# Gated graph steps: turned chunks in the gate banks, first sums begun tile by tile, and one meeting of the engines between stages

### What is the reference?

```python
def _L2_gnn_ref(prop_state, A, in_W, in_b, out_W, out_b, r_W, r_b, z_W, z_b, h_W, h_b, ...):
    Af = A.astype(prop_state.dtype); AfT = Af.T
    state = prop_state
    for _ in range(5):
        s_in, s_out = state @ in_W.T + in_b, state @ out_W.T + out_b
        a_in, a_out = Af @ s_in, AfT @ s_out
        a = jnp.concatenate([a_in, a_out, state], axis=-1)
        r, z = jax.nn.sigmoid(a @ r_W.T + r_b), jax.nn.sigmoid(a @ z_W.T + z_b)
        joined = jnp.concatenate([a_in, a_out, r * state], axis=-1)
        h_hat = jnp.tanh(joined @ h_W.T + h_b)
        state = (1.0 - z) * state + z * h_hat
    return jnp.tanh(state @ o1_W.T + o1_b) @ o2_W.T + o2_b

h = jnp.maximum(_layernorm(x), 0.0)
x = x + _L2_gnn_ref(h, adj, ...)      # the third of four such layers
```

### Which lines change?

Between stages, the second meeting is taken away. Semaphores get fixed numbers in one of four ranges of 32. A stage that ends only leaves its range marked as used; the next stage's `block()` has GpSimd clear the used ranges ahead of its own block. A last clearing and meeting stands at the program's end. Branches of the program carry the list of used ranges along each arm.

In the gated steps, all three chunks are turned in gate banks (`gate[0]`, `gate[1]` for the first two, `gate[2]`, `gate[3]` for the last), with semaphores of their own (`turn_mm`, `turn_hi`, `turn_lo`), so the two `sums` banks serve sums alone. The next step's sums are begun in pieces: tiles 0 and 1 of the first sum ahead of the last chunk's products with the reset state, tiles 2 to 7 after them, tiles 0 to 3 of the second sum ahead of the last chunk's transposes, and its tiles 4 to 7 behind them. Each piece waits for the turned chunk it reads. The first two gate products of the last chunk wait until the first chunk's halves are out of their banks, and the transposes wait until the sigmoids have read the gate banks.

```diff
     def block(self):
-        self.ctx.callback(self.clear)
+        self.ctx.callback(self.leave)
+        for r in Scope.used:
+            self.nc.gpsimd.sem_clear(range(self.FIRST + self.SIZE * r, self.FIRST + self.SIZE * (r + 1)))
+        Scope.used = []
         return self.ctx.enter_context(self.nc.Block())
-    def clear(self):
-        self.nc.clear_and_free_semaphores(self.sems)
-        self.nc.all_engine_barrier()
+    def leave(self):
+        for sem in self.sems:
+            self.nc.release_semaphore(sem)
+        Scope.busy.remove(self.range)
+        Scope.used.append(self.range)
...
-            return (sums[number[("turn", c, q)] % 2], sums_mm) if c < 2 else (gate[q], last_mm)
+            return gate[q if c < 2 else 2 + q]
...
-            def begin(step, m):
-                pe.wait_ge(sums_lo, U * step + 2)
-                sum_tiles(0, m, range(8))
+            def begin(step, m, tiles):
+                if tiles[0] == 0:
+                    pe.wait_ge(sums_lo, U * step + m + 1)
+                pe.wait_ge(turn_lo, 6 * step + 2 * (tiles[-1] // 4) + 2)
+                sum_tiles(0, m, tiles)
...
                 for m in range(6):
                     pe.wait_ge(gate_out, 6 * G + m + 1)
+                    if c == 2 and m < 2 and not last:
+                        pe.wait_ge(turn_lo, 6 + turns(step, 0, m))
                     mm = products(gate[m], m, range(M), pair, w, True, False)
...
-                    if m == 3 and turn_last_chunk:
+                    if m == 3 and c > 0 and not last:
                         turn(step, c - 1)
+                if c == 2 and not last:
+                    begin(step + 1, 0, range(0, 2))
                 pe.wait_ge(rs_lo, G + 1)
...
                 for q in range(2):
-                    bank, ok = turn_bank(c, q)
-                    if c < 2:
-                        pe.wait_ge(sums_lo, U * step + number[("turn", c, q)] + 1)
+                    bank = turn_bank(c, q)
+                    pe.wait_ge(gate_out, 6 * (3 * step + min(c + 2, 3)) + (q if c < 2 else 2 + q) + 1)
...
                 if not last:
-                    begin(step + 1, 0)
+                    begin(step + 1, 0, range(2, 4))
+                    begin(step + 1, 0, range(4, 8))
+                    begin(step + 1, 1, range(0, 4))
                     turn(step, 2)
-                    begin(step + 1, 1)
+                    begin(step + 1, 1, range(4, 8))
```

More of the change, by code:

```diff
@@ L24 @@
 class Scope:
+    FIRST, SIZE, RANGES = 124, 32, 4
+    busy, used = [], []
     def __init__(self, nc, ctx, tag):
-        self.nc, self.ctx, self.tag, self.sems = nc, ctx, tag, []
+        self.nc, self.ctx, self.tag, self.sems, self.range = nc, ctx, tag, [], None
     def sb(self, name, shape, dt, side=None):
@@ L36, in sem, with clear_all, __init__, second @@
     def sem(self, name):
-        self.sems.append(self.nc.alloc_semaphore(f"{self.tag}_{name}"))
+        if self.range is None:
+            self.range = min(r for r in range(self.RANGES) if r not in Scope.busy + Scope.used)
+            Scope.busy.append(self.range)
+        assert len(self.sems) < self.SIZE
+        number = self.FIRST + self.SIZE * self.range + len(self.sems)
+        self.sems.append(self.nc.alloc_semaphore(f"{self.tag}_{name}", num=number))
         return self.sems[-1]
     def block(self):
-        self.ctx.callback(self.clear)
+        self.ctx.callback(self.leave)
+        for r in Scope.used:
+            self.nc.gpsimd.sem_clear(range(self.FIRST + self.SIZE * r, self.FIRST + self.SIZE * (r + 1)))
+        Scope.used = []
         return self.ctx.enter_context(self.nc.Block())
-    def clear(self):
-        self.nc.clear_and_free_semaphores(self.sems)
-        self.nc.all_engine_barrier()
+    def leave(self):
[3 more added lines that the diff above has]
+        Scope.used.append(self.range)
+    @staticmethod
+    def clear_all(nc):
+        for r in Scope.used:
+            nc.gpsimd.sem_clear(range(Scope.FIRST + Scope.SIZE * r, Scope.FIRST + Scope.SIZE * (r + 1)))
+        Scope.used = []
+        nc.all_engine_barrier()
+class Branches:
+    def __init__(self):
+        self.before = list(Scope.used)
+    def second(self):
+        self.left, Scope.used = Scope.used, self.before
+    def join(self):
+        Scope.used = sorted(set(Scope.used + self.left))
 class Chain:
@@ L312, in by_partition, with fetch @@
     return dram.rearrange("(k p) o -> p k o", p=128)
-def fetch(block, s, loads):
+def fetch(block, loads, fetched):
     @block.sync
@@ L319, in _ @@
         if loads:
-            fetched = s.sem("fetched")
             for buffer, source in loads:
@@ L330, in layernorm_relu @@
         b = layernorm_buffers(s, [s.ps(f"tp{i}", [128, 512], F32) for i in range(3)])
+        fetched = s.sem("fetched")
         block = s.block()
-        fetch(block, s, loads)
+        fetch(block, loads, fetched)
         layernorm_programs(g, b, block)
@@ L420, in cosine_attention @@
             so.sem(k) for k in ("rows_ok", "rows_turned", "kept_wide", "kept"))
-        outer.callback(so.clear)
+        outer.callback(so.leave)
         open_front(nc, g, d["x"], d["adj"], wT, by_partition(d["L0_WT"]), adj, wh, nsq)
         long = nc.values_load(g.near[0:1, 0:1], min_val=0, max_val=1)
+        branches = Branches()
         with nc.If(long == 1):
@@ L426, in cosine_attention @@
         with nc.Else():
+            branches.second()
             rest_of_graph(nc, g, adj)
@@ L429, in cosine_attention @@
                          early[:, 0:2 * NP].rearrange("p (e i) -> p e i", i=NP), early[:, 2 * NP:3 * NP])
+        branches.join()
 PT_RING = 5
@@ L2188, in gated_steps @@
         rs_ok, rs_hi, rs_lo, upd, new_ok = (s.sem(k) for k in ("rs_ok", "rs_hi", "rs_lo", "upd", "new_ok"))
-        last_mm, last_hi, last_lo = (s.sem(k) for k in ("last_mm", "last_hi", "last_lo"))
+        turn_mm, turn_hi, turn_lo = (s.sem(k) for k in ("turn_mm", "turn_hi", "turn_lo"))
         biased, part_ok = s.sem("biased"), s.sem("part_ok")
         block = s.block()
-        uses = [("sum", c, m) for c in range(3) for m in range(M)]
-        uses += [("turn", c, q) for c in range(2) for q in range(2)]
+        uses = [(c, m) for c in range(3) for m in range(M)]
         U = len(uses)
@@ L2200, in turn_bank, with turns @@
         def turn_bank(c, q):
-            return (sums[number[("turn", c, q)] % 2], sums_mm) if c < 2 else (gate[q], last_mm)
+            return gate[q if c < 2 else 2 + q]
+        def turns(step, c, q):
+            return 6 * step + 2 * c + q + 1
         def each_step(eng, whole):
@@ L2216, in _ @@
             pool.sem_inc(h_mm, 2)
-            pool.sem_inc(last_lo, 2)
+            pool.sem_inc(turn_lo, 6)
         @block.tensor
@@ L2226, in sum_tiles @@
                     for p in range(2):
-                        mm = pe.matmul(sums[number[("sum", c, m)] % 2][:, 0:w], nm[p][:, t, f * 128:(f + 1) * 128],
+                        mm = pe.matmul(sums[number[c, m] % 2][:, 0:w], nm[p][:, t, f * 128:(f + 1) * 128],
                                        adj[:, t, a:a + w], start=t + p == 0, stop=t == NT - 1 and p == 1)
                 return mm
-            def begin(step, m):
-                pe.wait_ge(sums_lo, U * step + 2)
-                sum_tiles(0, m, range(8))
+            def begin(step, m, tiles):
[3 more added lines that the diff above has]
+                sum_tiles(0, m, tiles)
             def add_up(step, c):
                 for m in range(M):
-                    n = number[("sum", c, m)]
+                    n = number[c, m]
                     if n < 2:
-                        pe.wait_ge(last_lo, 2 * step + 2)
+                        pe.wait_ge(turn_lo, 6 * step + 6)
                         mm = sum_tiles(c, m, range(8, NT))
@@ L2256, in products, with gates @@
                 return mm
-            def gates(step, c, turn_last_chunk):
+            def gates(step, c, last):
                 a, w = CHV[c]
@@ L2264, in gates @@
                 rpair = [(rs[0][:, k, 0:w], rs[1][:, k, 0:w]) for k in range(2)]
-                pe.wait_ge(sums_lo, U * step + number[("sum", c, M - 1)] + 3)
+                pe.wait_ge(sums_lo, U * step + number[c, M - 1] + 3)
                 pe.wait_ge(st_lo, G + 1)
@@ L2291, in turn @@
                                               g.hT[:, f, t * 128:(t + 1) * 128], g.ident[:, :])
-                    mm.then_inc(ok, 1)
+                    mm.then_inc(turn_mm, 1)
             def whole(step, last):
@@ L2296, in whole @@
                 add_up(step, 1)
-                gates(step, 0, False)
+                gates(step, 0, last)
                 add_up(step, 2)
-                gates(step, 1, not last)
-                gates(step, 2, not last)
+                gates(step, 1, last)
+                gates(step, 2, last)
                 if not last:
-                    begin(step + 1, 0)
+                    begin(step + 1, 0, range(2, 4))
```

(20 more changed lines are left out.)

### What did one profiled run look like?

The page is one execution under the profiler, slowest core; times in us unless marked ns, Lnnn a source line. Parts: engine busy times, 40 slices in busy tenths (PEclk is TensorE's granted clock), DMA queues, the critical chain, the costliest instruction groups (busy, mean ns, idle before and its releaser), DMA issues. The chain is left out here.

```text
span 1171.0 us, 20094 instructions
## 1 busy us (share of the span) xinstructions
PE 979.5 (84%) x7735; PEld 689.4 (59%) x7735; DVE 743.1 (63%) x1234; ACT 503.6 (43%) x873; POOL 253.2 (22%) x192
## 2 busy tenths in 40 slices
PE   5679955799998687979799899998999967469883
PEld 4558822699997555837545455454554535268883
DVE  4666466898986647737415645356463537599964
ACT  5653234667663644553323333233332324444532
POOL 1000001688883000020000000000000020168870
PEclk9889987899999798979889999999999989779997
DMA  8000010000000100050000000000000000000001
GB/s 299 9 1 1 1 38 0 1 1 0 0 1 2 29 1 1 1 154 9 1 1 1 0 0 0 0 0 1 0 0 0 1 15 6 1 2 1 0 3 49
DMA packets 14634, 18.45 MB, mean 16 GB/s; under 512 B 4346, under 2 KB 12434, under 8 KB 14556
## 3 DMA queue, kind: packets, MB, share of 16 engines
q1 hardware_dynamic: 14284, 17.20, 4.4%
q10 hardware_dynamic: 272, 0.26, 0.1%
HBM read 16.07 MB, written 1.39 MB: 15 GB/s over the span
## 5 line engine op out<-in xcount | busy, mean ns | idle before, releaser
L1305 DVE SCALAR_TENSOR_TENSOR gat8h_neg<-gat8h_row,gat_hj,g_AT 128x586 f16<-128x586 f32 (+1 forms) x176 | 146.8, 914 | 20.3 <-PE gat8h_ag L1161 15.6
L1152 PE MATMUL gat8h_ag<-gat8h_vv,gat8h_neg 128*128 128x260 f16 x792 | 146.1, 276 | 10.3 <-ACT gat8h_vv L1253 10.3
L1154 PE MATMUL gat8h_ag<-gat8h_vv,g_AT 128*128 128x130 f16 x792 | 141.2, 221 | 0.0
L2227 PE MATMUL steps_sums<-g_AT,ggnns_nm 128*128 128x512 f16 (+1 forms) x660 | 131.7, 359 | 9.6 <-DVE ggnns_nm L2452 6.8
L2254 PE MATMUL steps_gate<-steps_uv,ggnns_gw 128*128 128x512 f16 (+1 forms) x540 | 115.1, 354 | 0.0
L1532 DVE SCALAR_TENSOR_TENSOR gat3h_neg<-gat3h_row,gat_hj,g_AT 128x1354 f16<-128x1354 f32 x72 | 110.7, 1617 | 6.1 <-ACT gat3h_copied L1491 5.6
L1395 PE MATMUL gat3h_ag<-gat3h_vv,gat3h_neg 128*128 128x132 f16 x968 | 94.2, 224 | 20.5 <-DVE gat3h_neg L1532 9.0
L2227 PEld LDWEIGHTS steps_sums<-g_AT,ggnns_nm 128*128 128x128 f16 x660 | 64.4, 99 | 74.6 <-DVE ggnns_nm L2452 8.1
L1395 PEld LDWEIGHTS gat3h_ag<-gat3h_vv,gat3h_neg 128*128 128x128 f16 x968 | 89.7, 99 | 25.2 <-DVE gat3h_neg L1532 11.0
L1396 PE MATMUL gat3h_ag<-gat3h_vv,g_AT 128*128 128x66 f16 x968 | 93.3, 195 | 0.0
L1152 PEld LDWEIGHTS gat8h_ag<-gat8h_vv,gat8h_neg 128*128 128x128 f16 x792 | 77.6, 98 | 23.3 <-DVE gat8h_neg L1305 10.6
(11 more groups left out here) (414 smaller groups left out, 2023.4 us busy)
## 6 DMA issues: line engine op xcount, KB each, us to landing
cos_space<-in_adj_dram SPq DMA_DIRECT2D x6, 677.0 KB, 16.0
cos_early<-in_adj_dram SPq DMA_DIRECT2D x4, 677.0 KB, 10.8
out_dram<-g_x SPq DMA_DIRECT2D x5, 256.0 KB
g_x<-in_x_dram SPq DMA_DIRECT2D x2, 512.0 KB, 5.1
l_mw<-in_L_lin_dram SPq DMA_DIRECT2D x2, 512.0 KB, 4.0
pre_wst<-in_r_WT_dram SPq DMA_DIRECT2D x1, 768.0 KB, 6.7
pre_wst<-in_z_WT_dram SPq DMA_DIRECT2D x1, 768.0 KB, 8.5
pre_wst<-in_h_WT_dram SPq DMA_DIRECT2D x1, 768.0 KB, 9.6
```

The source lines that it names most:

```text
L1152: pe.matmul(out[:, 0:4 * V1], neg[c][:, t, off:off + 128], vv[e][:, t, 0:4, :], start=t == 0, stop=False)
L1154: pe.matmul(out[:, 2 * V1:4 * V1], g.AT[:, t, i * 128:(i + 1) * 128], vv[e][:, t, 4:6, :], start=False, stop=False)
L1305: dve.scalar_tensor_tensor(out=neg[c][:, t, 0:valid[c]], in0=line(c), scalar=hj[:, t, bass.ds(h, 1)], in1=g.AT[:, t, starts[c]:starts[c] + ...
L2227: mm = pe.matmul(sums[number[("sum", c, m)] % 2][:, 0:w], nm[p][:, t, f * 128:(f + 1) * 128], adj[:, t, a:a + w], start=t + p == 0, stop=t ...
```

### How fast was the old version?

| what | value |
|---|---|
| median of three runs | 1174.36 us |
| profiled execution | 1172.78 us |
| its span in the trace | 1171.0 us |
| TensorE matmul, busy | 979.5 us (84%) |
| VectorE, busy | 743.1 us (63%) |
| ScalarE, busy | 503.6 us (43%) |
| gated steps, from about 586 us, one step from 742 to 815 us | TensorE busy 69.74 of 73.00 us, granted clock 1.00 |

### What was expected?

TensorE was taken to set the pace in the gated steps, with all engines standing in the second meetings. The sum was 1174.4 - 7.1 (four turns) - 6.4 (16 meetings) = 1160.9 us, predicted as 1161 us, range 1156 to 1167.

### What happened to the run time?

Change in run time: -1.0%.

The changed kernel takes 1160.47 us (median of five runs, 1159.05 to 1165.55), beside 1175.32 us for the kernel before: a ratio of 0.9897, interval 0.9873 to 0.9921, or 12 us less (9 to 15); the medians alone lie 14.9 us apart. Its five runs fall into two groups, three at 1159.1 to 1160.5 us and two at 1165.3 and 1165.6 us, the two at a mean granted clock of 0.917 and 0.918 instead of 0.922 to 0.927. The profiled execution of after took 1159.05 us.

The account below looks back on a forecast made before the run.

Parts of the forecast that it names:

- the first term: Gated steps: 1.8 us less at each of four turns between steps, 7.1 us in all.
- the second: Stage boundaries: 16 of 17 second meetings go at 0.4 us each, 6.4 us in all.
- Eight matmuls fewer behind the transposes: Turns of the gated steps: 20 matmuls instead of 28 behind the transposes, whose moment stays; 1.8 us less each.
- That the stage's gain is the kernel's gain: Gated steps: their 7.1 us over four turns was taken off the kernel's 1174.4 us in full.
- The order needs the banks: Gated steps: sums fill waits, 0.9 us before reset products and 1.8 us before transposes; order and banks not separated.
- The meetings, 16 x 0.4 us: Stage boundaries: 16 second meetings removed at 0.4 us each, the last of 17 kept; 6.4 us less.
- GpSimd's clearing mostly unseen: Start of the next stage: GpSimd's clearing moves there and mostly does not show; no size given.
- All meetings on the path: Stage boundaries: all 6.4 us of removed meetings count, because every engine stands in them.
- The slower way: Gated steps: late-drained gate banks cost 1.3 us at each of four turns, saved meetings return; 1179.6 us, slower 0.02.

### Why was the prediction right, and where its terms were off?

The time forecast was 1161 us and 1160.5 us was measured. The main cause is idle time taken out at two places: TensorE's waits at the four turns between gated steps, and the second meeting of all engines between stages. The new steps alone made the kernel 4.3 us faster (2.5 to 6.1), the new end of a stage alone 9.3 us (5.7 to 12.7). In the traces the steps became 6.5 us and the boundaries between stages 8.4 us shorter. The forecast had 7.1 and 6.4 us: its sum held, but the first term was too large and the second too small. That the times agree within 1 us is luck: the two misses offset each other in part, a part of the second is no work of the change (below), the clock moved the first MLP by 3.1 us one way and the second MLP with the prelude behind it by 3.1 us the other, and the changed kernel's own five runs spread over 6.5 us.

**Eight matmuls fewer behind the transposes: right.** The prediction said that VectorE's chain fixes the moment of a turn's last transposes, so that only matmuls moved ahead of them count, 8 x 0.222 = 1.8 us a turn. The trace has 20 matmuls in 4.48 us where 28 took 6.21 us. With all eight tiles of the second sum put behind the transposes again, and everything else of the change kept, the kernel took 1170.2 us and the gain in the steps was gone: a turn that kept its clock cost 1.74 us more, and a step took 72.90 us. A step became 1.55 us shorter, not 1.8, since the transposes start 0.13 us behind the new state instead of 0.05 us and the rest of the step lost another 0.1 us. Over four turns and the rest of the stage this came to 6.5 us where 7.1 us were forecast.

**That the stage's gain is the kernel's gain: not borne out.** With the new steps alone the kernel gained 4.3 us (2.5 to 6.1), less than the stage's 6.5 us, and than the 7.8 us that its own profile shows for the stage. In the profiles of the three kernels that have the new steps, the second MLP and the attention prelude behind the steps took 62.4 to 64.2 us; in the three with the old steps 61.1 to 61.6 us. But it was 62.3 us too in the kernel with the second sum behind the transposes, whose steps are longer than before. The granted clock was 0.76 and 0.79 in two stretches there after the change, 0.85 and 0.90 before it: TensorE stays longer at the lower of its two levels (1.2 of 2.4 GHz). But with the new steps alone the cosine stage, ahead of them, also took 2.7 us longer at a lower clock, so a part of this is one execution against another. How much the steps cause was not settled.

**The order needs the banks: in part.** The prediction gave the gain to filled waits and moved matmuls together. The old kernel with four tiles of the second sum moved ahead, and nothing else, took 71.82 us a step beside 72.71 before and 71.16 after: a little over half of the gain is order alone. The gate banks without the moved second sum gave nothing, 72.90 us a step at an undisturbed clock; both are needed for the whole. The wait of 1.69 us for the second chunk's rows cannot be used there, as the turned chunk occupies the bank that the first sum needs; with the old banks it stayed in every turn.

**The meetings, 16 x 0.4 us: too small.** At an ordinary boundary the size was right: 0.40 us on average at fourteen of them. But behind the cosine stage, where two meetings were forecast to give 0.8 us, 2.87 us went: 2.05 us for the meetings, and 0.82 us because VectorE happened to stand for a shorter time behind a branch. Coming out of the branch, VectorE reached the second meeting there 3.5 us after ScalarE, and ScalarE's 1.28 us table load had to wait for both. With one meeting put back at each end of a stage the kernel took 1165.7 us, VectorE was late at the meeting again (its drain at 153.0 us beside ScalarE's at 150.2) and 6.8 of the 8.4 us at the boundaries returned; of the other 1.6 us 0.8 are again VectorE's shorter stand, and 0.8 are left for the clearing. On branches the Trainium skill says, in "Runtime: NRT & Kernel Launch", Instruction fetch mechanics, that a taken branch whose target is not at hand makes the engine stand until the code has come. The trace agrees so far as VectorE stood 2.84 us behind its branch after the change, and 3.66 us before it, for nothing that the profile names; no row ties the stand to a fetch. Beside this the first MLP took 47.6 us after the change and 50.7 us before, at a clock of 1.00 and 0.93 in its second half. Without the second meetings it took 47.6 to 48.0 us in all three profiles, with them 50.3 to 50.7 us in three and 48.0 us in a fourth, so it is open whether the meetings have a part in it.

**GpSimd's clearing mostly unseen: right, but for one place.** It delays GpSimd's first memset in one stage by some 0.2 us behind the other engines, and nobody waits for it there. At the start of the gated steps TensorE does wait: its first sum needs the last of GpSimd's five semaphore increments behind the clearing, and starts 0.93 us after the stage before, where it was 0.83 us before the change and 0.53 us with the old steps and the new end of a stage. **All meetings on the path: not quite.** Behind the first attention's heads VectorE, which has a branch to take there, is idle for 3.22 us with the meeting and for 3.54 us without it.

**The slower way**, gate banks that come free late, did not occur: the new waits on them are 1.4 us in all, and the reset products, which are next, do not wait at all in four of their five steps.

### What carries over to other kernels?

Where an engine waits at the turn of a loop for a chain on another engine, count the work that stands behind the wait's end and move of it as much ahead as fits; the waits in front of it are worth filling only because that lets more be moved. A meeting costs its own few tenths of a microsecond and, where one engine comes late, everything that the others could have begun meanwhile: look at each engine's arrival, not at the meeting's length. And read a gain of a few microseconds in the stage where it arises, since the clock of thinly used stages moves the whole by as much.

### What did the runs show of the hardware?

- A wait of TensorE of 2.47 us before the transposes was followed, in three of four turns, by a fall of the granted clock (0.52 from 805.7 to 809.2 us); waits of 1.69 us before the next step's first sum (the kernel before) and of 0.74 us before the transposes (after) were not. So an idle gap lengthened by 1.7 us cost twice: 1.74 us for the work moved back and 1.67 us for the clock (74.57 against 72.90 us a step).
- An engine can stand about 3 us behind a branch at which nothing that the trace names holds it: VectorE 2.84 and 3.18 us at two places after the change, ScalarE 0.12 us at the first of them. Behind the cosine stage VectorE's stand was 2.84 to 3.82 us in seven profiles.
- A meeting with GpSimd's clearing ahead of it takes 0.40 us from the path on average; without the clearing, in the kernel with the meeting put back, some 0.35 us.
